# A fused MoE transformer layer: expert 3's weights split by ScalarE and VectorE in the last shared steps, GELU pieces kept elsewhere

## The diff under test

Expert 3 is split as expert 2 is: ScalarE copies its high part after each of the shared steps 16 to 23, and VectorE takes its low part in eight pieces. To make room, expert 2's pieces move from steps 11 to 18 to steps 8 to 15, so that VectorE's pieces of it now stand between the routing's instructions. `hid`, the GELU pieces of the shared expert, moves from memory that belongs to ring place 3 to the place of `xgT` and `hg`, with 4 buffers instead of 5. ScalarE's `flat_base(3)` moves ahead of the exponential of the router. GpSimd splits nothing of expert 3; it loads expert 3's weights earlier, gathers rows in another order, and waits for VectorE's pieces by a semaphore of their own.

```diff
--- before.py
+++ after.py
@@ -49,7 +49,7 @@
 TILES = (2 * T - 1) // P + NE
 CAP = -(-T // P)
 RING = 4
-HB = 5
+HB = 4
 EW = 2 * KD * F
 UPW = KD * F
 NX = NE + 1
@@ -119,6 +119,10 @@
         turning = ExitStack()
         qk = sb("qk", [P, 2, 2, GT], where=turning)
         turning.close()
+
+        sharing = ExitStack()
+        hid = sb("hid", [P, HB, 2, SN], F32R, where=sharing)
+        sharing.close()
         xgT = sb("xgT", [P, 2, 2, KD, P], F32R)
         hg = sb("hg", [P, 2, F])
         xg = sb("xg", [P, 2, D])
@@ -187,7 +191,6 @@
         trs = sb("trs", [P, 2 * NPT], where=tok)
         tnb = sb("tnb", [P, NPT], where=tok)
         tok.close()
-        hid = sb("hid", [P, HB, 2, SN], F32R, where=early)
 
         early.close()
 
@@ -236,7 +239,7 @@
         slot_free = sem("slot_free")
         empty_row = sem("empty_row")
         w_in = [sem(f"w_in{i}") for i in range(2)]
-        w_free, w_ready = sem("w_free"), sem("w_ready")
+        w_free, w_free_low, w_ready = sem("w_free"), sem("w_free_low"), sem("w_ready")
         s_up, s_act, s_lo, s_down, s_base = (sem(n) for n in ("s_up", "s_act", "s_lo", "s_down", "s_base"))
         x_in = [sem(f"x_in{i}") for i in range(2)]
         x_tr, x_hi, x_lo = sem("x_tr"), sem("x_hi"), sem("x_lo")
@@ -424,11 +427,18 @@
                 ins.then_inc(s_pool, 1)
                 pool.wait_ge(s_pool, link_count[0])
 
+            def half_split(m):
+
+                if m // 2 in (2, 3):
+                    pool.wait_ge(w_free_low, m - 3)
+                else:
+                    pool.wait_ge(w_free, m + 1 if m < 4 else m - 3)
+
             def load_weights(n):
 
                 if n < 2 * NX:
                     if n >= 2:
-                        pool.wait_ge(w_free, n - 1)
+                        half_split(n - 2)
                     pool.dma_start(stage[:, n % 2, :], (w_up, w_dn)[n % 2][n // 2, :, :]).then_inc(w_in[n % 2], 16)
 
             def tiles_before(x):
@@ -444,7 +454,7 @@
 
             def turn_done(x):
 
-                pool.wait_ge(w_free, 2 * x + 2)
+                half_split(2 * x + 1)
                 pool.sem_inc(w_ready, 4)
 
             def prepare_half(x, part, c0=0, c1=UPW):
@@ -453,7 +463,7 @@
 
                     pool.wait_ge(ffn_done, tiles_before(x - RING) + 1)
                     pool.sem_inc(slot_free, 1)
-                elif x in (RING - 1, RING) and part == 0:
+                elif x == RING and part == 0:
 
                     pool.wait_ge(ffn_done, 1)
                 last = split(x, part, c0, c1)
@@ -590,18 +600,18 @@
                     pool.indirect_dma_start(out, bass.IndirectOffsetOnAxis(ap=dest[:, t:t + 1].bitcast(U32), axis=0),
                                             xy_all[:, t, :], None, compute_op=ALU.add).then_inc(y_out, 16)
 
+            load_weights(6)
             pool.wait_ge(r_table, 1)
             pool.wait_ge(trash_in, 32)
             for n in range(2):
                 pool.wait_ge(xn_out[n], 16 * (NG // 2))
-            gather_rows(0, 6)
-            load_weights(6)
-            gather_rows(6, 10)
+            gather_rows(0, 4)
             load_weights(7)
             turn_done(2)
-            gather_rows(10, FREE_ROWS)
-            prepare_half(3, 0)
-            prepare_half(3, 1)
+            gather_rows(4, FREE_ROWS)
+            load_weights(8)
+            load_weights(9)
+            turn_done(3)
             pool.wait_ge(base_out, 16 * (NSG + 1))
             pool.wait_ge(r_additions, 1)
 
@@ -772,15 +782,17 @@
                 act.wait_ge(l_turned, q + 1)
                 nc.scalar.activation(lturn[:, SN * q:SN * (q + 1)], ps[0:NE, 7, 0:SN], ACT.Copy).then_inc(l_taken, 1)
 
-            def expert_high(n):
+            def expert_high(x, n):
 
                 part, k = n // 4, n % 4
                 if k == 0:
-                    act.wait_ge(w_in[part], 16 * 3)
-                if n == 0:
+                    act.wait_ge(w_in[part], 16 * (x + 1))
+                if n == 0 and x == 2:
                     act.wait_ge(base_kept, 16 * NG)
+                elif n == 0:
+                    act.wait_ge(r_table_mm, 1)
                 c = slice(UPW * part + 512 * k, UPW * part + 512 * (k + 1))
-                nc.scalar.activation(ring[:, 2, 0, c], stage[:, part, 512 * k:512 * (k + 1)], ACT.Copy).then_inc(p_high, 1)
+                nc.scalar.activation(ring[:, x, 0, c], stage[:, part, 512 * k:512 * (k + 1)], ACT.Copy).then_inc(p_high, 1)
 
             shared_act(0, 2)
             flat_high(2)
@@ -794,15 +806,14 @@
             shared_act(5, 6)
             logits_copy(1)
             logits_copy(2)
+            flat_base(3)
             act.wait_ge(r_sub, 1)
             nc.scalar.activation(rout[:, 1, :], rout[:, 0, :], ACT.Exp).then_inc(r_exp, 1)
             shared_act(6, 8)
-            flat_base(3)
-            shared_act(8, 11)
-            for n in range(8):
-                shared_act(11 + n, 12 + n)
-                expert_high(n)
-            shared_act(19, NSG * KF)
+            for x in (2, 3):
+                for n in range(8):
+                    shared_act(8 * (x - 1) + n, 8 * (x - 1) + n + 1)
+                    expert_high(x, n)
 
             def x_high(s, c, first=False):
                 act.wait_ge(x_tr, s + 3)
@@ -1391,6 +1402,16 @@
             flat_low(3)
             shared_parts(5, 6)
 
+            def expert_low(x, n):
+
+                part, k = n // 4, n % 4
+                dve.wait_ge(p_high, 8 * (x - 2) + n + 1)
+                c = slice(UPW * part + 512 * k, UPW * part + 512 * (k + 1))
+                last = v.tensor_tensor(ring[:, x, 1, c], stage[:, part, 512 * k:512 * (k + 1)],
+                                       ring[:, x, 0, c].bitcast(F32), ALU.subtract)
+                if k == 3:
+                    last.then_inc(w_free_low, 1)
+
             n3 = lambda a: a.rearrange("p (n e) -> p n e", e=NE)
             over_e = lambda a: a.unsqueeze(2).to_broadcast([P, NT, NE])
             rank = small[:, S_RANK:S_RANK + NE].unsqueeze(1).to_broadcast([P, NT, NE])
@@ -1426,7 +1447,7 @@
             shared_parts(8, 9)
             shared_end(0, SG)
             shared_parts(9, 10)
-
+            expert_low(2, 0)
 
             dve.wait_ge(r_prefix, 1)
             link(v.tensor_copy(rtab[:, 0, :], ps[:, 6, NE * NT:NE * (NT + 1)]))
@@ -1444,6 +1465,7 @@
             link(v.tensor_tensor(n3(rout[:, 5, :]), n3(ps[:, 6, 0:NE * NT]),
                                  rtab[:, 3, :].unsqueeze(1).to_broadcast([P, NT, NE]), ALU.add))
             shared_parts(10, 11)
+            expert_low(2, 1)
             for k in range(2):
                 link(v.tensor_tensor(rout[:, 6 + k, :], rout[:, 5, :], rpick[:, k, :], ALU.mult))
                 last = v.tensor_reduce(slot[:, NT * k:NT * (k + 1)], n3(rout[:, 6 + k, :]), AX.X, ALU.add)
@@ -1457,6 +1479,7 @@
             link(v.scalar_tensor_tensor(out=lane[:, :], in0=turn_count[:, :], scalar=-float(P), in1=slot[:, :],
                                         op0=ALU.mult, op1=ALU.add))
             shared_parts(11, 12)
+            expert_low(2, 2)
             v.tensor_copy(in_tile[:, :, TILES - 1:], above[:, :, TILES - 1:])
             v.tensor_tensor(in_tile[:, :, 0:TILES - 1], above[:, :, 0:TILES - 1], above[:, :, 1:TILES], ALU.subtract)
             link(v.tensor_tensor(mark[:, :].rearrange("p (k n) -> p k n", k=2),
@@ -1466,9 +1489,13 @@
             v.tensor_tensor(told[:, :, 1, :], in_tile[:, :, :],
                             rsm[:, 3:5, :].rearrange("p k n -> p (k n)").unsqueeze(2).to_broadcast([P, TO, TILES]), ALU.mult)
             shared_parts(12, 13)
+            expert_low(2, 3)
             v.tensor_tensor(in_lane[:, :, :], lanes[:, :].unsqueeze(1).to_broadcast([P, TO, P]),
                             lane[:, :].unsqueeze(2).to_broadcast([P, TO, P]), ALU.is_equal).then_inc(r_told, 1)
-            shared_parts(13, TABLE_AT)
+            shared_parts(13, 14)
+            expert_low(2, 4)
+            shared_parts(14, TABLE_AT)
+            expert_low(2, 5)
 
             e3 = ecmp[:, :].rearrange("p (t e) -> p t e", e=NE)
             link(v.tensor_tensor(e3, small[:, S_TILE:S_TILE + TILES].unsqueeze(2).to_broadcast([P, TILES, NE]),
@@ -1497,35 +1524,28 @@
             v.tensor_copy(gate[:, :], ps[:, 6, TABLE + TILES:TABLE + 2 * TILES])
             v.tensor_scalar(dest[:, :], ps[:, 6, TABLE:TABLE + TILES], small[:, S_SPARE:S_SPARE + 1], None,
                             ALU.add).then_inc(r_table, 1)
-            def expert_low(n):
-
-                part, k = n // 4, n % 4
-                dve.wait_ge(p_high, n + 1)
-                c = slice(UPW * part + 512 * k, UPW * part + 512 * (k + 1))
-                last = v.tensor_tensor(ring[:, 2, 1, c], stage[:, part, 512 * k:512 * (k + 1)],
-                                       ring[:, 2, 0, c].bitcast(F32), ALU.subtract)
-                if k == 3:
-                    last.then_inc(w_free, 1)
-
             shared_parts(TABLE_AT, TABLE_AT + 1)
```

(21 more changed lines are left out.)

## What the kernel has to compute

```python
def _expert(x, w_up, w_down):                  # H = 256, F = 1024, float32
    h = jax.nn.gelu(jnp.einsum('bsh,hf->bsf', x, w_up), approximate=False)
    return jnp.einsum('bsf,fh->bsh', h, w_down)
...
h = _L0_tok_ref(x, ...)                        # layernorm, patch embedding, layernorm, positions, class token
h = jnp.concatenate([h, txt], axis=1)
h = h + _L0_attn_ref(_layernorm(h), wq, wk, wv)
# feed-forward on x = _layernorm(h):
shared_out = _expert(x, shared_up[0], shared_down[0])
probs = jax.nn.softmax(jnp.einsum('bsh,he->bse', x, router_w), axis=-1)
top_k_prob, top_k_idx = jax.lax.top_k(probs, 2)
gates = jnp.einsum('bsk,bske->bse', top_k_prob, one_hot(top_k_idx))
for e in range(8):
    routed_out = routed_out + gates[..., e:e + 1] * _expert(x, routed_up[e], routed_down[e])
return h + shared_out + routed_out + x
```

## Where the time went without the edit

| | before |
|---|---|
| median of 3 runs | 348.44 us (347.27 to 351.0) |
| the profiled execution's own time, and its span | 350.76 us, 348.9 us |
| TensorE matmuls busy | 307.1 us (88%) |
| GpSimd busy | 210.5 us (60%) |
| VectorE busy | 158.9 us (46%) |
| ScalarE busy | 146.4 us (42%) |
| shared steps on TensorE | about 92 to 170 us, one step some 2.1 us where nothing holds it |
| GpSimd splits expert 3 | 169.07 to 183.20 us, after the first `ffn_done` |
| routed tiles on TensorE | from 169.40 us, one tile some 6.68 us (the gate products of VectorE at 231.56 and 298.33 us are ten tiles apart) |

### One profiled run, no edit

The page is one execution under the profiler, slowest core; times in us unless marked ns, Lnnn a source line. Parts: engine busy times, 40 slices in busy tenths (PEclk is TensorE's granted clock), DMA queues, the critical chain, the costliest instruction groups (busy, mean ns, idle before and its releaser), DMA issues.

```text
span 348.9 us, 6653 instructions
## 1 busy us (share of the span) xinstructions
PE 307.1 (88%) x2049; PEld 275.3 (79%) x2050; DVE 158.9 (46%) x401; ACT 146.4 (42%) x328; POOL 210.5 (60%) x168
## 2 busy tenths in 40 slices
PE   0879589999578988999799999999999999999970
PEld 0457488877476978999689899899999989989970
DVE  3569856888342539665233333323323323332320
ACT  2657222277674725254253342343344334334210
POOL 3476490338672000347798889988899799425651
PEclk9999879999869899899999999999999999999997
DMA  7944304014344230048445443552344534133522
GB/s 259 308 83 150 137 15 151 2 46 146 111 151 144 91 113 2 23 132 272 156 152 168 180 127 80 184 178 84 114 150 150 151 60 60 30 45 45 62 30 30
DMA packets 21924, 39.90 MB, mean 114 GB/s; under 512 B 2913, under 2 KB 18226, under 8 KB 19602
## 3 DMA queue, kind: packets, MB, share of 16 engines
q0 software_dynamic: 7456, 25.43, 27.1%
q1 hardware_dynamic: 14162, 14.03, 12.7%
q10 hardware_dynamic: 288, 0.20, 0.2%
HBM read 28.84 MB, written 6.93 MB: 103 GB/s over the span
## 4 chain that ended last, share of the span: by engine, by line
PE 42%; POOL 13%; DMA 11%; issue 8%; DVE 7%; ACT 3%; POOLq 3%; SPq 0%; DVEq 0%
DMA out_tokens<-xy_all,dest 10%; PE ps L971 10%; PE ps L973 9%; PE ps L972 9%; PE ps L1022 7%; POOL ring L443 6%; PE ps L847 4%; POOL ring L442 3%; POOL out_tokens L590 3%; POOLq L587 2%; DVE h L1274 1%; PE ps L1093 1%; DVE st L1282 1%; ACT hn L709 1%; PE ps L942 1%
## 5 line engine op out<-in xcount | busy, mean ns | idle before, releaser
L443 POOL TENSOR_TENSOR ring<-stage,ring 128x512 fp32r<-128x512 f32 (+2 forms) x30 | 76.2, 2540 | 2.5
L1536 DVE TENSOR_TENSOR hgT<-ps,hgT 128x512 fp32r<-128x512 f32 x50 | 32.2, 686 | 72.2 <-ACT hgT L837 72.2
L971 PE MATMUL ps<-ring,hgT 128*128 x200 | 58.0, 290 | 2.1 <-DVE xy_all L1542 1.5
L590 POOL DMA_INDIRECT out_tokens<-xy_all,dest x25 | 39.6, 1583 | 27.4 <-DMA out_tokens<-xy_all,dest 15.4
L972 PE MATMUL ps<-ring,hgT 128*128 x200 | 55.9, 279 | 0.0
L973 PE MATMUL ps<-ring,hgT 128*128 x200 | 55.9, 279 | 0.0
L580 POOL DMA_INDIRECT xy_all<-normalized_tokens,dest x25 | 24.5, 979 | 44.3 <-DVE dest L1498 37.0
L829 ACT ACTIVATE hg<-ps 128x512 f32<-128x512 f32 x50 | 29.9, 598 | 47.7 <-PE ps L973 47.7
L971 PE MATMUL ps<-ring,xgT 128*128 x100 | 41.3, 413 | 1.1 <-issue 0.6
L442 POOL TENSOR_SCALAR ring<-stage 128x512 fp32r<-128x512 f32 (+2 forms) x30 | 38.6, 1285 | 2.7 <-PEq L1107 2.5
L971 PEld LDWEIGHTS ps<-ring,hgT 128*128 128x128 f32 x200 | 37.6, 188 | 2.5 <-issue 2.5
(11 more groups left out here) (192 smaller groups left out, 600.7 us busy)
## 6 DMA issues: line engine op xcount, KB each, us to landing
stage<-in_w_up POOLq DMA_DIRECT2D x9, 1024.0 KB, 5.5
stage<-in_w_dn POOLq DMA_DIRECT2D x9, 1024.0 KB, 5.6
xg<-xy_all SPq DMA_DIRECT2D x25, 128.0 KB, 2.0
xp<-in_patches SPq DMA_DIRECT2D x4, 384.0 KB, 7.0
normalized_tokens<-hn SPq DMA_DIRECT2D x4, 276.0 KB
residual_tokens<-h SPq DMA_DIRECT2D x4, 276.0 KB
ring<-in_tok_w SPq DMA_DIRECT2D x1, 768.0 KB, 6.4
base<-residual_tokens SPq DMA_DIRECT2D x2, 384.0 KB, 3.5
```

The lines of the kernel that those rows point to most:

```text
L443: return nc.gpsimd.tensor_tensor(lo, stage[:, part, c0:c1], hi.bitcast(F32), ALU.subtract)
L590: pool.indirect_dma_start(out, bass.IndirectOffsetOnAxis(ap=dest[:, t:t + 1].bitcast(U32), axis=0), xy_all[:, t, :], None, compute_op=ALU. ...
L971: nc.tensor.matmul(o, a[0], b[0], start=n == 0, stop=False)
L1536: v.tensor_tensor(hgT[:, c, 1, 4 * half:4 * half + 4, :], ps[:, turned_bank + half, :].rearrange("p (k t) -> p k t", k=4), hgT[:, c, 0, 4 ...
```

## On the chip

The edit cost 1.5% of the run time.

| | before | after |
|---|---|---|
| median, timed side by side on one chip | 349.76 us (10 runs) | 356.4 us (10 runs) |
| ratio, 95% interval | | 1.0151 [1.0094, 1.0208] |
| later on another chip, side by side | 350.82 us (29 runs) | 353.01 us (12 runs) |
| ratio there, 95% interval | | 1.0103 [1.0057, 1.0149] |
| the profiled execution's own time, span, mean granted clock | 350.76, 348.9 us, 0.96 | 357.1, 355.1 us, 0.951 |

GpSimd lost 13.2 us of work, VectorE and ScalarE gained 5.0 and 4.3 us, and the kernel became slower by 1.0 to 1.5%. The ratios compare the fast executions of each kernel alone, leaving out those more than 1.5% above its fastest, while the medians are those of all, so the medians do not divide to the ratios.

What follows compares the result with a forecast made beforehand. The prediction took TensorE to bound the routed tiles and VectorE to bind in the routing, where work is added; GpSimd did not bind. It summed 348.44 + 2.4 + 0.3 = 351.1 us, range 348.6 to 353.8.

Steps and rivals of the forecast that it cites:

- the largest term: Before in_lane in the routing: four low pieces of expert 2 on VectorE, about 0.6 us each, add 2.4 us.
- two more pieces behind in_lane: The fifth and sixth low pieces of expert 2 stand under the table product of 4.39 us and cost nothing.
- unchanged, only later: Routed stage and tail after the routing: forecast to follow unchanged, only later.
- The shared steps behind the table: Expert 3's eight pieces fall in steps of 2.1 us, with over 0.7 us to spare on VectorE: no cost.
- Expert 4's second load: In the first routed tiles: expert 4's last load falls beside the gather copies, +0.3 us, a guess.
- flat_base ahead of the exponential: In the router: the exponential comes about 2 us later, but picks still end before TensorE wants them: 0 us.
- GpSimd's 14 us: Splits leaving GpSimd bring later weights and gathers forward, but no routed product waits for them: 0 us.
- the forecast's strongest way out: At the end: GpSimd's addition queue, 14 us ahead, issues the last 2.8 us sooner, giving 348.0 us; no separate chance.

## Looking back

### Why the prediction was wrong

The forecast was 351.1 us, 2.7 us above the kernel before, with a range of 348.6 to 353.8 us. The first side-by-side timing gave 356.4 us against 349.76 us, a loss of 1.51% [0.94, 2.08], outside the range; a later one on another chip gave 353.01 against 350.82 us, 1.03% [0.57, 1.49]. The direction was right, and so was the largest term, the wait that was forecast. What failed is the rest of the sum, which was too small: everything behind that wait was put at 0.3 us, and TensorE's clock was not in it. Of the 5.3 us between forecast and measurement, 1.3 us are its base: it started from a median of three runs, 348.44 us, and ten runs of the same kernel gave 349.76.

**The main cause.** The change puts four low pieces of expert 2 on VectorE ahead of in_lane, in the one stretch where VectorE sets the pace. All four profiles that have them there take 17.08 to 17.10 us from shared step 10 to the table product, the three of the kernel before 14.68 or 14.69 us (one of them with flat_base moved), and the three with the four pieces elsewhere and nothing else in their way 14.68 to 14.70 us: 2.4 us. It is the largest steady term. The medians do not show it: on one chip the kernel with the four pieces off the chain took 353.44 us and the changed kernel 353.01 us. But the two ran at different clocks. The span of an execution times its mean granted clock is an estimate of its length with most of the clock's share taken out: over 19 executions of the kernel before it is 335.1 us (standard deviation 0.8), while their spans run from 344.7 to 349.6 us. By it the changed kernel takes 338.5 us (10 executions) and the one with the pieces off the chain 335.5 us (11), each mean with a standard error of about half a microsecond, so some 3 of the 3.4 us go with the pieces.

**The term of 2.4 us was right.** It came from four pieces at 0.60 us from start to start, and the profile gave 2.40. That two more pieces behind in_lane would cost nothing, since they stand under the table product, also held: VectorE was done with the next GELU piece before TensorE asked for it.

**The step that failed: the rest "unchanged, only later".** The forecast let the routed tiles and the end of the kernel follow unchanged, counted the table product at its old 4.39 us, put expert 3's eight pieces in the last shared steps at nothing, and allowed 0.3 us in all, for the neighbourhood of a weight load. In the first profile after the change, three stretches behind in_lane grew by 1.63, 0.43 and 0.41 us, 2.5 us together. The largest, 1.63 us, is the clock's: the table product took 5.83 us. The next three paragraphs take them in turn.

**The granted clock: not in the sum.** Behind the wait for the tables TensorE runs 52 matmuls without a gap. They took 7.8 us at a clock of 0.78 in the kernel before, and in two profiles of the same changed kernel 9.4 us at 0.64 and 6.25 us at 1.00. So a cost of 2.4 us in waits can end as 4.0 or as 0.9 us a few steps later. Taking the wait away had the reverse effect in one pair: 2.4 us shorter ahead of the tables, 1.55 us longer behind them, and a mean clock over 12 runs of 0.954 against 0.962. The Trainium skill, in "TensorE: Matmul & The Clock Gate", section "What's actually happening", says that the activity monitor runs free of the kernel, so that the same kernel can have a different number of slow matmuls from run to run; these two profiles agree, with 9.4 and 6.25 us. With the four pieces ahead of in_lane the stretch took 9.41 us twice and 6.23 and 6.25 us once each; without them, and with nothing else late, it took 7.78 to 7.82 us in all six profiles. Both profiles with 9.41 us are those in which steps 6 to 10 had run at 1.00; in the others they had run at 0.86 or 0.87. What decides between the two is not explained.

**The shared steps behind the table: left out.** The prediction gave them 0, since VectorE and ScalarE had time to spare. They took about 0.45 us more in all eight profiles of the changed kernel and its variants. Expert 3's pieces are not the reason, for they took 22.25 us without them too, against 21.80. Of this, 0.3 us is a longer wait for the output sum (0.5 instead of 0.2 us); a GELU piece now stands ahead of it in VectorE's order, which is the likely reason. The rest, in which a step takes 2.13 instead of some 2.11 us, was not traced. The new place of the GELU pieces, with four buffers, was not tried alone.

**The routed tiles: 0.4 to 0.65 us, where 0.3 us was guessed.** Expert 4's second load was given 0.3 us, with the gather copies as its rival for the DMA engines. In the changed kernel this 1 MB load is issued 0.46 us behind the transfer of the third routed tile's rows. Its two profiles take 0.41 and 0.65 us more for the routed tiles than before, but the wait for those rows is 0.66 and 0.69 us, as before: 0.2 and 0.4 us are a short idle time some 5 us later that no row explains, and the rest is 0.24 us more of busy TensorE. Only variants of the kernel showed a longer wait for rows: 1.3 and 1.5 us in all with the load 0.14 us behind them, and 4.8 us once with 0.46 us. Across the six profiles with that order the routed tiles took 0.3 to 5.4 us more than the 179.5 us of before, and 179.5 us where expert 3 was given back to GpSimd, which moves the load away. With the load held back by one wait they took 179.7 us instead of 181.5, but the timed medians of that pair differ by only 0.2 us. So the load can cost several microseconds in one execution; what it costs on average is not settled.

**flat_base ahead of the exponential: 0 in the trace, in part by luck.** The forecast saw that the exponential comes later and that the picks still end in time. It overlooked ScalarE's GELU pieces behind the exponential. In the profile after, TensorE waited 1.31 us for the first of them, and the stretch was no longer than before only because the kernel before ran it at a lower clock (0.86 against 1.00). Where the clock was 0.86, the moved kernel had no such wait either: alone on the kernel before, the move left every stretch within 0.08 us. That kernel was still timed at 0.84% [0.44, 1.25] above its neighbour, at a lower mean clock (0.960 against 0.966). No trace shows how the move would lower the clock, and it stays open.

**GpSimd's 14 us: 0 was right.** The busy time of GpSimd fell by 13.2 us and none of it came back. Nor did the forecast's strongest way out occur, in which a queue of additions ahead of time issues the last one 2.8 us sooner: in the profile after, the last two additions wait 3.0 us each for VectorE's gate products, which come from TensorE, and the routed tiles took in no profile more than 0.02 us less than before. The kernel before showed this already, for its last addition waited 1.28 us for such a gate product and not for the queue.

**What adds up.** The steady terms are 2.4 and 0.45 us; with the 0.4 to 0.65 us of the routed tiles that is about 3.3 to 3.5 us. The estimate with the clock taken out gives 3.4 us, and the two ratios 1.03 and 1.51% of 350 us, or 3.6 and 5.3 us. In the executions behind the first of these ratios both kernels had a mean clock of 0.964. For the second, the clocks of the kernel before are not known; the profile after lost 1.6 us to the clock behind the tables.

### What to carry to other kernels

Work that is moved off an engine which nothing waits for gains nothing, and it costs its full length where it lands in a dependent chain: read the busy time of the receiving engine in that stretch (9.15 of 10 us on VectorE from 135 to 145 us here), not over the span (46%). When a change moves the release of a big load, look at what small transfer on the critical path is issued within the same microsecond, and in more than one profile. And where the busiest stretch comes right behind a wait, allow a microsecond or two for the clock, in both directions, and do not expect that the microseconds taken out of the wait appear in the median: span times mean granted clock showed them here.

### What the runs showed of the hardware

- The same 52 matmuls of the changed kernel took 9.4 us (clock 0.64) in one profile and 6.25 us (1.00) in another; single products of 384 columns took 0.52 us at the lower level and 0.34 us at the higher.
- In four profiles with the longer wait ahead of them these 52 matmuls took 9.41, 9.41, 6.25 and 6.23 us, and in six profiles without it 7.78 to 7.82 us. Two kernels 2.4 us apart in their waits had nearly the same median (353.4 and 353.0 us), at mean clocks of 0.954 and 0.962.
- Over 19 executions of the kernel before, the span ran from 344.7 to 349.6 us and the mean granted clock from 0.955 to 0.975, and their product stayed at 335.1 us with a standard deviation of 0.8 us.
- Transfers of 128 KB within SBUF took 2.1 us at the median from issue to landing in the kernel before (the longest 5.3). With a 1 MB load from HBM issued 0.46 us behind the first of them, TensorE got its rows 6.1 us after their issue in one profile and 2.0 us after it in three others; the longest transfer took 8.4 us.
